# Causal attention inside a fused block: weighted sums of both query halves in one PSUM bank, and a three-bank ring for the row maxima

**Profile.** How to read it: one execution, slowest core, us unless ns; L and a number is a source line. 1 busy time by engine, 2 the same in 40 slices (tenths; PEclk the granted TensorE clock), 3 DMA queues, 4 the chain that set the end, 5 groups by cost and what they waited for, 6 DMA issues and landing times.

```text
span 583.0 us, 10994 instructions
## 1 busy us (share of the span) xinstructions
PE 529.4 (91%) x3498; PEld 334.5 (57%) x3522; DVE 425.5 (73%) x1425; ACT 258.3 (44%) x428; POOL 98.3 (17%) x215
## 2 busy tenths in 40 slices
PE   6979999879896999999999999999999986999995
PEld 2856777743463555555555555555544653687784
DVE  5886988884893776867778676876831878798874
ACT  2743222244523555465545555555477631122222
POOL 2210000011961122121311212121122130000000
PEclk8989999998997999999999999999999969899998
DMA  9794000000153000000000000000000160000002
GB/s 196 153 271 150 29 2 2 1 3 1 49 194 103 2 28 29 28 23 8 27 29 28 29 15 24 20 28 28 2 3 1 51 194 1 1 2 3 1 2 73
DMA packets 25094, 26.70 MB, mean 46 GB/s; under 512 B 6704, under 2 KB 18576, under 8 KB 25040
## 3 DMA queue, kind: packets, MB, share of 16 engines
q1 hardware_dynamic: 24176, 25.63, 15.4%
q10 hardware_dynamic: 864, 0.36, 0.2%
HBM read 17.04 MB, written 8.78 MB: 44 GB/s over the span
## 4 chain that ended last, share of the span: by engine, by line
PE 71%; DVE 13%; issue 4%; DMA 3%; POOL 3%; ACT 3%; SPq 2%; DVEq 0%
PE ps L1600 12%; PE ps L1672 12%; PE ps L1318 10%; PE ps L1645 9%; PE ps L1404 7%; PE ps L1419 5%; PE ps L1435 3%; DVE summed L1158 2%; PE ps L1596 2%; DVE xn L831 2%; DVE mxh L1161 2%; PE ps L1309 2%; DMA x<-in_L_attn_x 1%; DMA kn_d<-nl 1%; ACT probs L741 1%
## 5 line engine op out<-in xcount | busy, mean ns | idle before, releaser
L741 ACT ACTIVATE probs<-ps 128x1024 f32<-128x1024 f32 (+2 forms) x192 | 148.2, 809 | 115.7 <-PE ps L1645 115.6
L1161 DVE TENSOR_REDUCE mxh<-ps 128x1 f32<-128x512 f32 (+2 forms) x176 | 117.4, 690 | 47.0 <-PE ps L1600 44.9
L1600 PE MATMUL ps<-Kst,Qst 120*128 120x512 f32 (+3 forms) x384 | 132.8, 412 | 7.1 <-DVE mxh L1161 3.9
L1600 PEld LDWEIGHTS ps<-Kst,Qst 120*128 120x128 f32 x384 | 67.0, 192 | 64.2 <-DVE mxh L1158 23.3
L1645 PE MATMUL ps<-Qst,Kst 121*128 121x512 f32 (+3 forms) x384 | 95.4, 354 | 4.6 <-ACT probs L741 3.4
L1158 DVE CUSTOM_DVE_ANT_0 summed<-ps,maskf 128x384 f32<-128x384 f32 (+1 forms) x128 | 76.1, 621 | 20.9 <-PE ps L1600 19.1
L496 POOL TENSOR_SCALAR_AFFINE_SELECT probs<-probs 128x256 f32<-128x256 f32 x128 | 52.0, 406 | 225.5 <-ACT probs L741 224.8
L1672 PE MATMUL ps<-probs,Vst 128*32 128x512 f32 (+3 forms) x768 | 82.3, 501 | 0.0
L1645 PEld LDWEIGHTS ps<-Qst,Kst 121*128 121x128 f32 x384 | 67.0, 190 | 24.8 <-issue 8.3
L1318 PE MATMUL ps<-onehot,xp 128*128 128x512 bf16 (+1 forms) x250 | 66.7, 389 | 8.6 <-DVE onehot L910 7.1
L910 DVE TENSOR_SCALAR onehot<-iotab,posm 128x128 bf16<-128x128 bf16 (+1 forms) x352 | 60.4, 250 | 0.2
(11 more groups left out here) (181 smaller groups left out, 621.2 us busy)
## 6 DMA issues: line engine op xcount, KB each, us to landing
wgn<-in_L_ffn_gate_up_proj SPq DMA_DIRECT2D x8, 384.0 KB, 5.5
guT_d<-gus SPq DMA_DIRECT2D x6, 384.0 KB, 2.8
gus<-guT_d SPq DMA_DIRECT2D x6, 384.0 KB, 6.1
Kst<-kn_d SPq DMA_DIRECT2D x28, 64.0 KB
Qst<-qn_d SPq DMA_DIRECT2D x28, 64.0 KB
wdn<-in_L_ffn_down_proj SPq DMA_DIRECT2D x8, 192.0 KB, 6.7
dnT_d<-dns SPq DMA_DIRECT2D x6, 192.0 KB, 4.5
dns<-dnT_d SPq DMA_DIRECT2D x6, 192.0 KB, 7.5
```

Source lines behind the costliest of these rows:

```text
L741: e.activation(probs[n % RING][:, 2 * b:2 * b + 2, lo:BANK], ps[:, 2 * b:2 * b + 2, lo:BANK], ACT.Exp, scale=SCALE).then_inc(probs_ready, 1)
L1161: e.tensor_reduce(to, s.rearrange("p (q k) -> p q k", k=w), AX.X, ALU.max).then_inc(mx_ready, 1)
L1600: ins = e.matmul(ps[:, bank, i * w:(i + 1) * w], Qst[p][h][0:ROWS, column(b, jt * P):column(b, jt * P) + P], Kst[p][h][0:ROWS, column(b, o ...
```

**Timings so far.**

- median of 3 runs: 586.69 us (582.18 to 586.98)
- profiled execution: 584.9 us, span 583.0 us
- TensorE matmul busy (PE): 529.4 us, 91% of the span
- VectorE busy (DVE): 425.5 us, 73%
- ScalarE busy (ACT): 258.3 us, 44%
- GpSimd busy (POOL): 98.3 us, 17%

**Reference program.**

```python
k = (c_kv @ W_k_up).reshape(Bb, Tt, NH, HD)          # NH = 16, HD = 8
scores = jnp.einsum('bqhd,bkhd->bhqk', q, k)
scores = scores + jnp.einsum('bqr,bkr->bqk', q_rope, k_rope)[:, None]
scores = scores / scale
scores = jnp.where(causal[None, None], -jnp.inf, scores)
w = jax.nn.softmax(scores, axis=-1)
attn = jnp.einsum('bhqk,bkhd->bqhd', w, v).reshape(Bb, Tt, D_MODEL)
return attn @ W_o
```

**Change tried.** The steps of half 0 all come first, then those of half 1. Both halves' weighted sums go into bank 4, so the first weighted sum of a half waits until ScalarE has copied the half before. Banks 5, 6 and 7 form one ring, in which the 38 units, the two turns of maxima and the two turns of outputs of a pair take places in a fixed order. Four units of the pair after next are computed in the last step of a pair, and the turn of the joined maxima moves behind the first weighted sum of the next pair. The units' shares follow the widths of the steps. The load of the exponential's table moves ahead, and so do the first scores of pair 0.

```diff
-STEPS = [(0, 0), (0, 1), (1, 0), (0, 2), (1, 1), (0, 3), (1, 2), (1, 3), (1, 7), (1, 6), (1, 5), (1, 4)]
+STEPS = [(0, 0), (0, 1), (0, 2), (0, 3), (1, 0), (1, 1), (1, 2), (1, 3), (1, 7), (1, 6), (1, 5), (1, 4)]
...
-SHARE = [4, 3, 4, 3, 4, 3, 4, 4, 3, 3, 3, 0]
-LASTU = max(n for n in range(NS) if SHARE[n])
+SHARE = [4, 3, 2, 2, 4, 4, 4, 4, 2, 2, 3, 4]
+AHEAD = SHARE[NS - 1]
 LATE = OPENS[1]
 TH = BANK // P
-BEFORE = [sum(SHARE[:n]) for n in range(NS + 1)]
+BEFORE = [AHEAD + sum(SHARE[:n]) for n in range(NS + 1)]
+LATETURN, OLDOUT, EARLYTURN, NEWOUT = 0, 1, 3, CLOSES[0] + 2
+MBANKS = 3
+def quarter(n, k):
+    return BEFORE[n] + SHARE[n] * k // 4
+TURNPLACES = [quarter(n, 2) for n in (LATETURN, OLDOUT, EARLYTURN, NEWOUT)]
+ROUND = NU + len(TURNPLACES)
+def unit_place(m):
+    return m + sum(1 for v in TURNPLACES if v <= m)
+def turn_place(i):
+    return TURNPLACES[i] + i
+def ring_bank(place):
+    return 7 - place % MBANKS
+def out_bank(pair, j):
+    return ring_bank(turn_place((3, 1)[j])) if pair + 1 + j < NPAIR else 5
...
-                stage_shift(pair + 1, 1 - p, 1)
                 e.wait_ge(scores_done, (pair + 1) * 2 * NS)
                 stage_pair(pair + RING, p, 1)
+                stage_shift(pair + 1, 1 - p, 1)
...
-                    if n == DIAG[2] and pair + 1 < NPAIR:
+                    if n == DIAG[3] and pair + 1 < NPAIR:
...
+            table_for(ACT.Exp)
...
-                e.activation(oS[j][:, :], ps[:, 4 + j, :], ACT.Copy).then_inc(oS_ready, 1)
+                e.activation(oS[j][:, :], ps[:, 4, :], ACT.Copy).then_inc(oS_ready, 1)
...
-                    if n == CLOSES[0] + 2:
+                    if n == CLOSES[0] + 1:
...
             def attend(pair, first=False, last=False):
+                late, old, early, new = TURNPLACES
+                if last:
+                    shift(pair, 1)
+                    normalise(pair - 1, 1)
+                    normalise(pair, 0)
+                    half_early()
+                    return
+                maxima(pair + 1, AHEAD, late)
+                shift(pair, 1)
+                maxima(pair + 1, late, old)
                 if not first:
                     normalise(pair - 1, 1)
-                if last:
-                    normalise(pair, 0)
-                    half_early()
-                else:
-                    turned_at = BEFORE[CLOSES[0] + 3]
-                    maxima(pair + 1, BEFORE[1], turned_at)
-                    normalise(pair, 0)
-                    maxima(pair + 1, turned_at, NU)
-                    join(pair + 1)
-                    shift(pair + 1, 1)
+                maxima(pair + 1, old, early)
+                shift(pair + 1, 0)
+                maxima(pair + 1, early, new)
+                normalise(pair, 0)
+                maxima(pair + 1, new, NU)
+                join(pair + 1)
+                if pair + 2 < NPAIR:
+                    maxima(pair + 2, 0, AHEAD)
             e.wait_ge(mask_const, 2)
-            maxima(0, 0, NU, banks=4)
+            maxima(0, 0, TURNPLACES[2])
+            shift(0, 0)
+            maxima(0, TURNPLACES[2], NU)
             join(0)
-            shift(0, 1)
+            maxima(1, 0, AHEAD)
...
+            def bank_free(pair, place):
+                if place < 0:
+                    pair, place = pair - 1, place + ROUND
+                turns = [turn_place(i) for i in range(len(TURNPLACES))]
+                if pair < 0:
+                    by_act, by_dve = asm_outs(len(ASM) - 1)
+                    e.wait_ge(asm_act, by_act)
+                    e.wait_ge(asm_dve, by_dve)
+                elif place == turns[0] and pair >= 1:
+                    e.wait_ge(shf_ready, 2 * pair + 1)
+                elif place == turns[1] and pair >= 2:
+                    e.wait_ge(attn_ready, 2 * pair)
+                elif place == turns[2]:
+                    e.wait_ge(shf_ready, 2 * pair + 2)
+                elif place == turns[3] and pair >= 1:
+                    e.wait_ge(attn_ready, 2 * pair + 1)
+                elif place in turns:
+                    bank_free(pair, place - MBANKS)
+                else:
+                    e.wait_ge(mx_ready, pair * NU + place - sum(1 for v in turns if v < place) + 1 + RING)
...
+                place = turn_place((2, 0)[j])
                 if j == 0:
                     e.wait_ge(mx_ready, pair * NU + EARLYU + RING)
+                    bank_free(pair, place - MBANKS)
                 else:
                     e.wait_ge(mx_joined, pair + 1)
-                e.transpose(ps[0:4 * TH, 7 - j, 0:P], (mxh[0], mx)[j][:, :, :].rearrange("p q t -> p (q t)"), ident).then_inc(mx_turned, 1)
-            maxima(0, 0, 0, 0, NU, banks=4)
-            turn_maxima(0, 1)
...
+                    if pair + 1 < NPAIR:
+                        bank_free(pair + 1, place - MBANKS)
+                e.transpose(ps[0:4 * TH, ring_bank(place), 0:P], (mxh[0], mx)[j][:, :, :].rearrange("p q t -> p (q t)"), ident).then_inc(mx_turned, 1)
...
+            maxima(0, 0, TURNPLACES[2], with_values=True)
+            turn_maxima(0, 0)
+            maxima(0, TURNPLACES[2], NU - 4, with_values=True)
+            e.wait_ge(v_ready, NG)
+            e.wait_ge(ones_in, 16 * 2 * RING)
+            e.wait_ge(shift_in[0][0], 32)
+            scores(0, 0)
+            maxima(0, NU - 4, NU)
+            maxima(1, 0, AHEAD)
...
+                if pair + 1 + j < NPAIR:
+                    bank_free(pair + 1 + j, turn_place((3, 1)[j]) - MBANKS)
+                else:
+                    e.wait_ge(shf_ready, 2 * NPAIR + 1)
+                    e.wait_ge(attn_ready, u + 2)
...
+                def unit(n, k):
+                    a, b = quarter(n, k), quarter(n, k + 1)
                     if not last:
-                        maxima(pair + 1, 1 - p, half + p, BEFORE[n] + SHARE[n] * k // of, BEFORE[n] + SHARE[n] * (k + 1) // of)
+                        maxima(pair + 1, a, min(b, NU))
+                    if pair + 2 < NPAIR and b > NU:
+                        maxima(pair + 2, max(a, NU) - NU, b - NU)
...
-                        e.wait_ge(attn_ready, pair * 2 + j + 1)
+                        e.wait_ge(oS_ready, pair * 2 + j + 2)
...
-                        ins = e.matmul(ps[VW * q:VW * (q + 1), 4 + j, lo:BANK], Vst[p][:, b * TB + kt, h, :], probs[n % RING][:, q, lo:BANK],
+                        ins = e.matmul(ps[VW * q:VW * (q + 1), 4, lo:BANK], Vst[p][:, b * TB + kt, h, :], probs[n % RING][:, q, lo:BANK],
...
-                    if n == 1 and not first:
-                        turn_out(pair - 1, 1)
-                    if n == 0 and not last:
-                        if first:
-                            e.wait_ge(rope_copied, 4 * NC)
-                        e.wait_ge(stage_in[0][1 - p], 128 * (half + p + 1))
                     if n + 1 == LATE:
                         e.wait_ge(shift_in[1][p], 32 * (half + 1))
-                    if n == CLOSES[0] + 3:
-                        turn_out(pair, 0)
                     if n + 1 < NS:
-                        scores(pair, p, n + 1, unit)
+                        scores(pair, n + 1, unit)
                     elif not last:
                         e.wait_ge(shift_in[0][1 - p], 32 * (half + p + 1))
-                        scores(pair + 1, 1 - p, 0)
-                    if n == LASTU + 1 and not last:
-                        turn_maxima(pair + 1, 1)
+                        scores(pair + 1, 0)
+                        unit(n, 0)
+                        unit(n, 1)
...
+                    if n == LATETURN:
+                        turn_maxima(pair, 1)
+                    if n == OLDOUT and not first:
+                        turn_out(pair - 1, 1)
+                    if n == EARLYTURN and not last:
+                        turn_maxima(pair + 1, 0)
+                    if n == NEWOUT:
+                        turn_out(pair, 0)
+                    unit(n, 2)
+                    unit(n, 3)
```

More of the change, by code:

```diff
@@ L62 @@
 NU = len(UNITS)
-TURNED = EARLYU + 1
 def column(b, t):
@@ L1145, in _, with maxima @@
                 e.tensor_copy((Qst, Kst)[side][0][h][0:ROWS, piece(c)], ps[0:ROWS, ASMBANK[k // NC][c], :]).then_inc(asm_dve, 1)
-            def maxima(pair, first, last, banks=RING):
+            def maxima(pair, first, last):
                 for m in range(first, last):
-                    if m == TURNED:
-                        shift(pair, 0)
                     jt, o, w, q, nq = UNITS[m]
-                    s = ps[:, 7 - place_of(m) % banks, 0:nq * w]
+                    s = ps[:, ring_bank(unit_place(m)), 0:nq * w]
                     to = mxh[0 if jt < TH else 1 + o // BANK][:, q:q + nq, jt % TH]
@@ L1167, in shift @@
                 e.wait_ge(mx_turned, 2 * pair + j + 2)
-                e.tensor_scalar(shf[j][:, :], ps[0:4 * TH, 7 - j, 0:P], -1.0, None, ALU.mult).then_inc(shf_ready, 1)
```

(107 more changed lines are left out.)

**Predicted.** The prediction took TensorE to set the attention's pace, with waits for VectorE and issue, and VectorE close behind after the change. 586.7 - 25 (pairs) + 1.6 (copies) = 563 us, range 551 to 576 us.

**After the run.** Faster: a run takes 4.7% less time than it did.

The median fell from 586.69 us (582.18 to 586.98, 3 runs) to 556.28 us (555.18 to 558.29, 4 runs). The ratio is 0.953, with a 95% interval of 0.948 to 0.958. The profiled execution, the longest of the four, took 558.29 us, with a span of 556.6 us where the span before was 583.0 us.

What follows compares the result with a forecast made beforehand.

Steps and rivals of the forecast that it cites:

- this source: Ring of maxima with two banks: a new unit waits until VectorE has reduced the unit two places back; no separate size.
- the later turn of the joined maxima: End of a pair: the turn waits for the join; moved behind four drawn-in units and a weighted sum, the join is done.
- 1.8 us of waiting at the turn: Turn of the joined maxima at the end of the pair: its weight loads were read as waiting 1.8 us for VectorE.
- 3.6 us a pair over seven pairs, 25 us: Attention pairs that overlap with a next one: estimated saving of a little under two thirds of 5.7 us each.
- close to VectorE's limit: In a pair, VectorE's total with divisions would be close to TensorE's 29.3 us, so not all 5.7 us comes back.
- 5.7 us of waiting: Chain of one 35.03 us pair: about 16.4% is waiting, for VectorE (10.8%) and issue (5.6%).
- The 29.3 us that was left of the pair: TensorE's work on the chain of one pair, 84% of 35.03 us, beside the waiting.
- The copies: One bank for the sums: twice a pair a first sum waits for a 0.60 us copy, counted 0.1 us each, 1.6 us.
- The strongest way to the other side: Eight diagonal steps: bare copy and mask cost 16 us, the ring frees only 7 us: 596 us; slower had chance 0.04.

**Why the prediction was right, and which of its reasons were not.**

The forecast was 563 us, between 551 and 576 us; the measured median is 556.28 us.

**The main cause: the third bank of the ring of maxima.** TensorE could not start a unit of maxima, a block of scores that VectorE reduces, before VectorE had freed the bank of the unit two places back. With everything of the change but that bank, the kernel took 584.84 us and one pair of heads followed another after 35.63 us (before: 35.02 us). With the bank given to the weighted sums, as a second one, the kernel took 585.96 us and a pair again 35.63 us. With it in the ring the kernel took 556.28 us and a pair 31.89 us. That the wait was for VectorE is shown by leaving out half of the columns of its reductions: this took 2.2 us from a pair of the kernel before, and 0.3 us from a pair of the new one. The prediction named this source first, and that held.

It also counted on the shares by width and on the later turn of the joined maxima. With three banks, the old shares and no units computed a pair early, a pair took 32.39 us, so the shares and the early units together are worth 0.5 us of a pair; with two banks, order and shares by width alone left a pair at 35.29 us. The prediction read 1.8 us of waiting at the turn, but its rows held the turns of two pairs; it was 0.9 us a pair. The turn's place was not undone by itself, so its own share of the gain is open. The order of steps was not undone beside three banks either: one bank can hold the sums of only one half, so the halves must come one after the other, and the order is what sets the third bank free.

**The size: 3.6 us a pair over seven pairs, 25 us.** Measured: 35.02 - 31.89 = 3.13 us, 22 us over seven pairs. The last copy of an output starts at 431.19 us in the profile after and at 455.25 us before, 24.1 us earlier: the second copy of the first pair came 4.2 us earlier, the five distances behind it brought 15.7 us, the next one 3.9 us and the last one 0.3 us. If the first pair gained as much as those behind it, some 2 us came from the lead-in and the last two distances, beyond the 22 us. From the last copy to the end the profiled executions took 125.4 us after and 127.8 us before. That tail was between 123.6 and 128.2 us in the profiles of all kernels of this case, so this difference is not put down to the change. The spans differ by 26.4 us and the medians by 30.4 us; the kernel before had medians of 581.76 to 585.91 us in later series of runs, so some 1 to 5 us of the 30.4 us may be scatter. That the forecast lies only 7 us from the median is in part luck: a pair was credited with 0.5 us too much, 3 us in all, while the copies were charged 1.6 us that did not show and the 2 us beyond the pairs were not in the sum; these errors nearly cancel.

**The failed reason: "close to VectorE's limit".** The prediction took 5.7 us of waiting from the chain and gave back only a little under two thirds, since VectorE would be almost as loaded as TensorE. The fraction, 3.1 of 5.7 us, was near the truth by luck; its reason was wrong. VectorE was busy 25.0 us of a pair of the new kernel. With its reductions cut to half their columns the new kernel still took 31.61 us a pair, and with six causal masks moved from TensorE onto VectorE it got faster, 30.58 us. TensorE fills the pair, 31.87 us busy of 31.90 us. The 5.7 us were never all idle time of TensorE. Where a unit waited for its bank, the chain went back over the whole reduction that freed it, but TensorE had run scores for a part of that reduction and waited only for the rest. The chain of the kernel before shows the reduction:

```profile
346.43 0.70 DVE mxh L1161
```

The timeline of TensorE shows scores (line 1645) at the same time, and only 0.38 us of idle time before the unit:

```profile
346.46 0.34 PE L1645 MATMUL ps<-Qst,Kst 121*128 121x128 f32 x2
347.17 0.50 PE L1600 MATMUL ps<-Kst,Qst 120*128 120x512 f32 x1 [0.38 <-DVE mxh L1161]
```

So the chain gave the scores 19.7% of 35.03 us before, 6.9 us, and 27.5% of 31.9 us after, 8.8 us, for the same 48 matmuls: 1.9 of the 2.6 us that did not come back. The 29.3 us that was left of the pair was not TensorE's floor; the floor was 31.6 to 31.9 us. TensorE's busy time before, 33.6 of 35.0 us, erred on the other side: by its idle time only 1.4 us was to be had. The truth, 3.1 us, lay between the two readings.

**The copies: 0.1 us each, 1.6 us in all.** The prediction charged this for the first sum of a half, which waits until ScalarE has copied the half before. With two ring banks, one shared bank of sums and two separate ones both gave 35.63 us a pair, and in the new kernel the chain holds no copy. The term was zero as far as these runs can tell; with three ring banks it was not tested, since a second bank of sums is then not free.

**The strongest way to the other side** was ScalarE's copy and GpSimd's mask standing bare in front of the weighted sums, at 596 us. It did not come about: the time is the other way, and the new kernel's pair has neither copy nor mask on its chain.

The Trainium skill, "Perfetto Trace Analysis", section "Optimization Strategy", says that the same gap repeating on the engine that should be saturated can mean that there is not enough PSUM for the next tile. The traces agree: before, waits for VectorE were 10.8% of the chain of a pair, and with one more bank in the ring the chain holds none. The same page, section "Matmul Optimizations", advises to make use of all eight banks. Both kernels do (four for scores, then two and two before, one and three after), so that rule would not have told them apart; what counted is which stage had the spare bank.

**What to carry to other kernels.**

A ring between two engines can stall the faster one while the slower one is idle a quarter of the time: what counts is whether the one buffer wanted next is free, and here a third buffer was worth more (3.1 us a pair, with the rest of the change) than halving the columns that the consumer reads (2.2 us). To pay for it, look for a stage whose second buffer hides nothing; here it was the accumulator, once the steps were put in an order in which only one sum is open at a time. The chain's share of the other engine overstated here what could be won (5.7 us, 3.1 us won), and the idle time of the waiting engine understated it (1.4 us); the way to the floor is to make the suspected engine faster by leaving work out and to see where the period stops falling.

**What the runs showed of the hardware that was not expected.**

Masked reductions without a wait between them overlap. In the version with all masks on VectorE the timeline shows them (start us, us, engine, line and operation):

```profile
268.48 0.42 DVE L1176 CUSTOM_DVE_ANT_0 summed<-ps,maskf 128x256 f32<-128x256 f32 x1
268.82 0.08 DVE L1176 DVE_READ_ACCUMULATOR2_ANT mxh<- 128x1 f32 x1
268.82 0.42 DVE L1176 CUSTOM_DVE_ANT_0 summed<-ps,maskf 128x256 f32<-128x256 f32 x1
269.17 0.08 DVE L1176 DVE_READ_ACCUMULATOR2_ANT mxh<- 128x1 f32 x1
```

One of 256 columns is shown as 0.42 us, and its accumulator read as 0.08 us, but the next one starts 0.34 us later. Two therefore take 0.69 us, from 268.48 us to 269.17 us. Three plain reductions of 512 columns, 0.69 us each by their rows, run in 1.92 us together in the same trace (from 276.24 us), so one starts (1.92 - 0.69) / 2 = 0.61 us after the other: the two masked ones cost hardly more than the one they replace. Durations added up had given 1.0 us. On TensorE, most mask matmuls had 0.23 us of the new kernel's chain, and taking it out gave back 0.16 to 0.19 us.
